# Squares reloaded by partitions of tokens, the last rows' adds ahead of their low parts, and the first transfers and splits reordered

## What was changed

The four loads of each move are cut another way. Before, load `of` filled one quarter of the columns in all 128 partitions, with the block index `at` (4) outermost in the access pattern. Now load `at` fills all columns of 32 partitions, with the 32 partitions outermost, then `of` (4), then 256 elements. The size of each load and its 1 KB pieces are as before, and whoever reads still waits for all four. VectorE does all four adds of the last rows before any of their low parts. At the start, TensorE's warm-up products read a tile of ones that VectorE sets as its first instruction, instead of the identity from GpSimd, and there are 8 instead of 7; the small parameters are loaded from ScalarE's queue; the loads of weight chunks 3 and 4 and of the rest of `w2` wait for earlier chunks; and ScalarE splits chunk 0 of `w2` before chunk 3 of `w1`.

```diff
-WARM_UPS = 7
+WARM_UPS = 8
...
+        warm = sb("warm", [P, P])
...
             for k in (1, 2):
                 a, z = W1_CHUNKS[k]
                 sp.dma_start(w1_raw[:, a:z], w1s[:, a:z]).then_inc(sw1_landed[k], 16)
-            sp.dma_start(sm[:], small).then_inc(small_landed, 16)
             sp.dma_start(w2_raw[:, 0:2], w2s[:, 0:2]).then_inc(sw2_landed[0], 16)
+
             for k in (3, 4):
                 a, z = W1_CHUNKS[k]
+                sp.wait_ge(sw1_landed[k - 2], 16)
                 sp.dma_start(w1_raw[:, a:z], w1s[:, a:z]).then_inc(sw1_landed[k], 16)
+            sp.wait_ge(sw2_landed[0], 16)
             sp.dma_start(w2_raw[:, 2:8], w2s[:, 2:8]).then_inc(sw2_landed[1], 16)
...
-                for of in range(QUARTERS):
-                    sp.dma_start(to[:, of], squares[m, SQ * of:SQ * (of + 1)].rearrange("a at f -> at a f")).then_inc(turn_landed, 16)
+                for at in range(QUARTERS):
+                    sp.dma_start(to[SQ * at:SQ * (at + 1)],
+                                 squares[m, :, at].rearrange("(of a) f -> a of f", of=QUARTERS)).then_inc(turn_landed, 16)
...
             act.dma_start(w1_raw[:, 0:1], w1s[:, 0:1]).then_inc(sw1_landed[0], 16)
+            act.dma_start(sm[:], small).then_inc(small_landed, 16)
...
-            after = {(0, 0): [(high_w1, 3), (high_w2, 0)], (0, 1): [(high_w1, 4)], (0, 2): [(high_w2, 1)],
+            after = {(0, 0): [(high_w2, 0)], (0, 1): [(high_w1, 3)], (0, 2): [(high_w1, 4), (high_w2, 1)],
...
+            v.memset(warm[:], 1.0).then_inc(warm_ready, 1)
             v.memset(run_sum[:], 0.0).then_inc(dve_step, 1)
...
                     v.tensor_tensor(last_sum[:, c, last_cols(r)].rearrange("p (c q b) -> p q c b", c=DC, q=QUARTERS),
                                     last_rows(r, c).rearrange("p (c q b) -> p q c b", c=DC, q=QUARTERS), sums,
                                     ALU.add).then_inc(last_rows_added, 1)
+            for r in range(RH):
                 for c in range(IC):
...
-                    nc.tensor.matmul(hid[0][:, 0:P], ident[:], ident[:], start=True, stop=True)
+                    nc.tensor.matmul(hid[0][:, 0:P], warm[:], warm[:], start=True, stop=True)
...
+            pe.wait_ge(warm_ready, 1)
+            warm_up(WARM_UPS)
             pe.wait_ge(ident_ready, 1)
-            warm_up(WARM_UPS)
```

More of the change, by code:

```diff
@@ L181, in build @@
         ident_ready = sem("ident_ready")
+        warm_ready = sem("warm_ready")
         consts_ready = sem("consts_ready")
```

## The computation

```python
# L0: shared MLP + the two chosen experts of each batch
out = 0
for e in range(4):
    h = gelu(x @ ew1[e] + eb1[e]); y = h @ ew2[e] + eb2[e]
    out = out + w_be[:, e] * mask[e] * y              # two of four w_be are not zero
x = x + out + gelu(x @ sw1 + sb1) @ sw2 + sb2
# L1: the same numbers reshaped, not transposed
w = scale * weight * y[:, None, :]; w = w * rsqrt(sum(w * w, axis=2) + 1e-8)
E = x.reshape(b, in_f, img_size)
x = x + einsum('boi,bil->bol', w, E).reshape(b, img_size, out_f)
```

## Where the time went without the edit

| what | value |
|---|---|
| time, median of 3 runs | 274.12 us (273.74 to 274.19) |
| profiled execution | 273.65 us, span 271.9 us |
| TensorE busy | 266.6 us, 98% of the span, 1292 matmuls |
| VectorE busy | 184.8 us, 68% |
| ScalarE busy | 115.0 us, 42% |
| chain that ended last, by engine | PE 89%, DVE 4%, DMA 3% |
| chain, share of the loads of `rows` | 2.4% |
| store of `turned`, 512 KB, issue to landing | 2.6 us |
| spacing of the first 512-column matmuls in the chain, at 6.01 us and at 7.22 us | 0.43 us, 0.23 us |

### One profiled run, no edit

How to read it: one execution, slowest core, us unless ns; L and a number is a source line. 1 busy time by engine, 2 the same in 40 slices (tenths; PEclk the granted TensorE clock), 3 DMA queues, 4 the chain that set the end, 5 groups by cost and what they waited for, 6 DMA issues and landing times.

```text
span 271.9 us, 3824 instructions
## 1 busy us (share of the span) xinstructions
PE 266.6 (98%) x1292; PEld 227.1 (84%) x1292; DVE 184.8 (68%) x389; ACT 115.0 (42%) x211; POOL 21.6 (8%) x63
## 2 busy tenths in 40 slices
PE   7999999999999999999999999999999999999994
PEld 6788888788788888888888888889999988889984
DVE  3795879463698479856558658559989565639265
ACT  4753232222556564444444422247523341366630
POOL 2400000258700000000100000000000000000000
PEclk9999999999999999999999999999999999999999
DMA  6940000003404400340000421220021200131204
GB/s 184 382 172 2 0 1 0 2 0 127 185 2 154 157 0 22 139 155 2 2 2 2 155 112 47 93 68 2 2 77 66 76 21 2 78 135 55 96 31 154
DMA packets 8192, 20.17 MB, mean 74 GB/s; under 512 B 1376, under 2 KB 4192, under 8 KB 7136
## 3 DMA queue, kind: packets, MB, share of 16 engines
q1 hardware_dynamic: 7872, 19.46, 20.0%
q10 hardware_dynamic: 288, 0.26, 0.3%
HBM read 15.52 MB, written 4.19 MB: 73 GB/s over the span
## 4 chain that ended last, share of the span: by engine, by line
PE 89%; DVE 4%; DMA 3%; ACT 1%; issue 1%; SPq 1%; POOL 0%; DVEq 0%; POOLq 0%
PE hid L781 15%; PE mlp L781 14%; PE mlp L782 14%; PE mlp L783 14%; PE hid L783 14%; PE hid L782 14%; DMA rows<-squares_dram 2%; PE hid L778 1%; DMA squares_dram<-turned 1%; DVE acc L664 1%; DVE h_lo L705 1%; SPq L326 1%; DVE acc L638 1%; DVE turned L624 0%; DVE rows_lo L630 0%
## 5 line engine op out<-in xcount | busy, mean ns | idle before, releaser
L526 ACT ACTIVATE gelu<-hid,b 128x512 f32<-128x512 f32 x64 | 44.1, 690 | 93.7 <-PE hid L783 92.0
L742 DVE CAST h_hi<-gelu 128x512 fp32r<-128x512 f32 x88 | 37.5, 426 | 62.5 <-ACT gelu L526 62.1
L781 PE MATMUL hid<-x_hi,w_hi 128*128 128x512 f32 (+1 forms) x190 | 72.2, 380 | 0.0
L782 PE MATMUL hid<-x_lo,w_hi 128*128 128x512 f32 (+1 forms) x190 | 71.9, 378 | 0.0
L783 PE MATMUL hid<-x_hi,w_lo 128*128 128x512 f32 (+1 forms) x190 | 71.8, 378 | 0.0
L781 PE MATMUL mlp<-h_hi,w_hi 128*128 128x512 f32 (+1 forms) x176 | 66.4, 377 | 0.0
L783 PE MATMUL mlp<-h_hi,w_lo 128*128 128x512 f32 (+1 forms) x176 | 66.4, 377 | 0.0
L782 PE MATMUL mlp<-h_lo,w_hi 128*128 128x512 f32 (+1 forms) x176 | 66.3, 377 | 0.0
L744 DVE TENSOR_TENSOR h_lo<-gelu,h_hi 128x512 fp32r<-128x512 f32 x88 | 61.6, 700 | 3.0
L781 PEld LDWEIGHTS hid<-x_hi,w_hi 128*128 128x128 f32 x190 | 35.7, 188 | 6.5 <-DVE w_lo L671 0.4
L783 PEld LDWEIGHTS hid<-x_hi,w_lo 128*128 128x128 f32 x190 | 35.7, 188 | 6.3
(11 more groups left out here) (139 smaller groups left out, 196.1 us busy)
## 6 DMA issues: line engine op xcount, KB each, us to landing
w_raw<-in_w1e_dram SPq DMA_DIRECT2D x4, 1024.0 KB, 4.8
w_raw<-in_w2e_dram SPq DMA_DIRECT2D x4, 1024.0 KB, 4.9
squares_dram<-turned SPq DMA_DIRECT2D x4, 512.0 KB, 2.6
acc<-in_xt_dram SPq DMA_DIRECT2D x3, 512.0 KB, 9.4
rows<-squares_dram SPq DMA_DIRECT2D x12, 128.0 KB
out_dram<-acc SPq DMA_DIRECT2D x6, 256.0 KB, 2.1
w_raw<-in_w1s_dram SPq DMA_DIRECT2D x3, 256.0 KB, 5.6
w_raw<-in_w2s_dram SPq DMA_DIRECT2D x1, 768.0 KB, 7.8
```

The lines of the kernel that those rows point to most:

```text
L526: nc.scalar.activation(gelu[:, n % G_RING], hid_bank(n)[:], ACT.Gelu_apprx_tanh, bias=by).then_inc(gelu_ready, 1)
L742: v.tensor_copy(h_hi[:, n % H_RING], gelu[:, n % G_RING]).then_inc(h_hi_ready, 1)
L781: nc.tensor.matmul(to, s_hi, m_hi, start=first, stop=False)
L782: nc.tensor.matmul(to, s_hi, m_lo, start=False, stop=False)
```

## Measured

The edit saved 0.6% of the run time.

The changed kernel takes 272.28 us (median of 4 runs, 272.13 to 272.35), against 274.15 us (273.74 to 274.20) of the kernel before on the same chip: 1.87 us less, a ratio of 0.994 with a 95% interval of 0.9928 to 0.9952. The four executions now lie within 0.22 us, those before within 0.46 us.

The account below looks back on a forecast made before the run. TensorE, 98% busy, was taken to bound the kernel, leaving gains only at the two ends: 0.68 + 0.2 + 0.25, about 1.1 us off 274.12, so 273.0 us, 8 in 10 between 272.3 and 273.6.

Parts of the forecast that it names:

- Four engines become sixteen: Reloads of the squares: outermost 4 uses four of sixteen DMA engines, 32 uses most; rows land about 3 us sooner.
- TensorE's wait at the end: Start of `conv(2)`: TensorE begins at 262.49 instead of 262.11, waiting for the rows; earlier rows save 0.38 us.
- VectorE's lag: Last outputs: VectorE ends 0.76 us behind TensorE; earlier rows and grouped adds let it catch up, one 0.43 us output remaining.
- The sum for the end: End of the kernel: TensorE's earlier finish and VectorE catching up give an end near 268.45, 0.68 us less in all.
- 0.2 us for the warm-up: Start: warm-up begins about half a microsecond before 1.52, TensorE leaves its slow spacing as much sooner, worth about 0.2 us.
- the wait before 12.79 us: Start: TensorE's wait for the low part of chunk 3 costs about 0.25 us and should vanish.
- the first term: Start: the earlier warm-up, with TensorE leaving its slow matmul spacing sooner, worth about 0.2 us.
- strongest danger: First 20 us: added waits delay chunks 3, 4 and rest of `w2`; TensorE stalls some 2 us more; 275.0 us; slower 0.04.

## Looking back

### Why the prediction was right in its direction and short in its size

The kernel became faster by 1.87 us, from 274.15 to 272.28 us. The forecast was 273.0 us, 1.1 us less than before, with a range from 272.3 to 273.6; the measured median lies 0.02 us under the lower bound, so the range held it only when rounded.

**The main cause.** Two parts carry most of the gain. The reloads of the squares now keep the DMA engines 87% busy at 277 GB/s instead of 24% at 86 GB/s: with the loads alone the kernel took 1.08 us less (ratio 0.996, 0.9944 to 0.9977). And at the start three loads that are not needed yet, and with them all that follow in their queue, are held back until earlier ones have landed: with those waits alone it took 0.66 us less (0.9967, 0.9954 to 0.9979). Together that is 1.74 of the 1.87 us. The intervals are wide, 0.6 to 1.5 us and 0.6 to 1.3 us, so what is left for the other edits is not resolved.

**Four engines become sixteen: right.** From a DMA share of 24% the forecast read that four of sixteen engines work, because a dimension of 4 stood outermost. In the changed kernel the share is 0.87 at 277 GB/s, the work of about 14 engines, and the rows are split at 257.84 us instead of 260.99, about as much sooner as forecast. A kernel with the old destination and 128 outermost, which leaves out the exchange of the blocks, took 273.14 us in its one run, against 273.31 us with the new loads alone, and its loads landed as fast (2.2 to 3.9 us). That speaks against the other explanation, that a partition is now written 4 KB in a row.

**TensorE's wait at the end, 0.38 us, and VectorE's lag, together 0.68 us: right.** From the last matmul of the MLP to the issue of the last store the trace has 7.17 us before and 6.49 us after, 0.68 us less. What the forecast put down to the earlier rows and the four adds together comes from the rows alone: with only the loads changed the distance is 6.49 us too. The adds moved alone give 6.78 us, 0.39 us less, of which 0.24 us are VectorE's and 0.15 us come from rows that landed nearer to the MLP's end in that execution.

**The sum for the end left out the last store: the step that failed first.** The forecast let the time from the last output to the end of the program stand. It fell from 2.74 to 2.26 us, 0.48 us. The stores before, and the busy time while they run (PE, PEld, DVE, ACT, POOL; PE clock, DMA share, GB/s):

```profile
266.93 1.00 SPq L332 DMA_DIRECT2D out_dram<-acc  x2
267.98 1.45 SPq L343 DMA_DIRECT2D out_dram<-acc  x3
269.16 0.35 ACTq L544 DMA_DIRECT2D out_dram<-acc  x1
...
268.00:269.00 1.00, 0.37 (x4) 0.16 (x2) 1.00 (x3) 0.00 (x0) 0.00 (x0) 1.00 1.03 383
269.00:270.00 1.00, 0.00 (x0) 0.00 (x0) 0.13 (x1) 0.00 (x0) 0.00 (x0) 1.00 1.00 332
```

And after:

```profile
264.67 1.15 SPq L337 DMA_DIRECT2D out_dram<-acc  x2
265.91 1.75 SPq L348 DMA_DIRECT2D out_dram<-acc  x3
268.04 0.35 ACTq L550 DMA_DIRECT2D out_dram<-acc  x1
...
268.00:269.00 1.00, 0.00 (x0) 0.00 (x0) 0.00 (x1) 0.00 (x0) 0.00 (x0) 1.00 0.46 156
```

Before, five of the last six stores, 0.9 of their 1 MB, were issued between 266.93 and 269.0 us, and the DMA engines were fully busy from 268 to 270 us (share 1.03 and 1.00), when the sixth, the last, was issued at 269.16. After, the first is issued at 264.67, 3.12 us behind the last MLP matmul instead of 4.94, and the share is 0.46 in the microsecond in which the last is issued. A second reading of the traces speaks for stores that wait for one another: from the issue of the first of them to the end of the span it takes 4.97 us before, and 4.91 to 5.08 us in the six other kernels that were run, however VectorE's last outputs lie; only with the full change, where the first store comes earliest, is it 5.63 us, and there the last issue plus 2.26 us sets the end. So before, the end seems to have been set by when the stores began. That is argued and not shown: no run changed the stores by themselves. It could have been weighed ahead of time: when a lag is removed, the stores that it had pressed together spread out.

**The start, 0.2 us for the warm-up and 0.25 us for the wait before 12.79 us: near for one pair of traces, too small for the typical run.** The traces of before and after differ by 0.44 us there:

```profile
7.05 0.40 PE L781 MATMUL hid<-x_hi,w_hi 128*128 128x512 f32 x1
...
12.38 0.39 PE L783 MATMUL mlp<-h_hi,w_lo 128*128 128x512 f32 x1
12.79 0.50 PE L781 MATMUL hid<-x_hi,w_hi 128*128 128x512 f32 x1
```

```profile
6.57 0.50 PE L789 MATMUL hid<-x_hi,w_hi 128*128 128x512 f32 x1
...
12.25 0.39 PE L791 MATMUL mlp<-h_hi,w_lo 128*128 128x512 f32 x1
12.48 0.39 PE L789 MATMUL hid<-x_hi,w_hi 128*128 128x512 f32 x1
```

TensorE begins its second weight chunk 0.48 us sooner, loses most of that in a wait of 0.45 us for the third, and is 0.13 us ahead at 12.25 us, where 0.2 us was forecast. The wait that is gone adds the other 0.31 us, where 0.25 us was forecast. But the first term was read from one execution. With the old warm-up TensorE began its second chunk anywhere from 6.60 to 7.26 us in six traces, with the new one at 6.57 and 6.73 us; no run changed the warm-up alone, or the order of ScalarE's splits alone, so what these are worth stays open.

The larger error is the arrival of the third weight chunk, also taken from one execution, in which ScalarE split it at 6.24 us. In four more traces without the waits it was split at 7.44, 7.82, 8.63 and 8.68 us, and TensorE stood still for up to 1.8 us for it. With the changed start alone the kernel took 1.00 us less (0.9965, 0.9951 to 0.9980), and with the three waits alone 0.66 us less. So by these medians the greater part comes from what the forecast had as its strongest danger, the added waits. They were feared to delay chunks 3 and 4 (from 0) and the rest of the second layer's weights. They do delay the last of these (ScalarE waits 1.4 us for it at 13.29 us), but that does not hold TensorE up, and the chunk that it is short of is split about 1 us sooner in the mean (6.76 us in three traces with the waits, 7.76 us in five without).

### What to carry to other kernels

Where loads are slow and the DMA share in that stretch is a plain fraction such as a quarter, look at the outermost dimension of the access pattern on both sides, and cut the transfer so that more stand there (4 gave a DMA share of 0.24, and 32 gave 0.87); the bytes and the pieces may stay the same. Transfers that are not needed yet can cost the one that is: issue them behind a wait for an earlier landing, and judge such a stretch by several executions, since one trace can show the lucky arrival. When an engine's lag at the end of a program is removed, count the stores as well, which may then wait less for one another.

### What the runs showed of the hardware that was not expected

With all first transfers issued at once, the DMA engines were busy for 78 to 96% of the time from 5 to 7 us but moved only 126 to 161 GB/s (five traces); with three waits that hold later transfers back, a share of 67 to 86% moved 204 to 258 GB/s (three traces). So a busy share alone does not tell the rate. What the engines do in that time, and which of the transfers held back is the costly one, was not tried and stays open. ScalarE's split of one 256 KB weight chunk, which waits for its arrival, came anywhere within 2.4 us in the five traces without the waits, and within 0.6 us in the three with them.
